# Values as weights and a sum by ones in the windowed attention of a two-layer kernel

**Profile.** One profiled execution on the slowest core, in us unless ns is written; L12 is line 12 of the kernel. 1 busy time (PEld: TensorE's weight loads), 2 busy tenths in 40 slices (PEclk: granted clock), 3 DMA queues, 4 the chain that ended last, 5 costly groups with the idle time before them and its releaser, 6 DMA issues. The chain is left out here.

```text
span 1045.3 us, 20843 instructions
## 1 busy us (share of the span) xinstructions
PE 945.7 (90%) x7850; PEld 648.3 (62%) x7850; DVE 753.5 (72%) x2106; ACT 467.3 (45%) x821; POOL 45.8 (4%) x60
## 2 busy tenths in 40 slices
PE   4589999999999999699999999998999885999996
PEld 2345555555655655436776777675676574888885
DVE  5787878788788778686857666687979753565653
ACT  2056675766666666373343525252525210323231
POOL 8000001010100000000000000000000000000000
PEclk9899999999999999899999999999999966999998
DMA  5452313031322220000000000000000000000000
GB/s 134 108 129 49 60 42 74 33 65 42 55 53 59 49 34 3 2 3 2 2 1 2 1 2 1 2 4 1 1 2 1 1 1 1 1 21 11 22 12 20
DMA packets 34932, 28.85 MB, mean 28 GB/s; under 512 B 5264, under 2 KB 33648, under 8 KB 34832
## 3 DMA queue, kind: packets, MB, share of 16 engines
q1 hardware_dynamic: 34832, 27.52, 11.6%
HBM read 18.10 MB, written 8.45 MB: 25 GB/s over the span
## 5 line engine op out<-in xcount | busy, mean ns | idle before, releaser
L670 DVE TENSOR_REDUCE l_mx<-ps 128x1 f32<-128x512 f32 (+3 forms) x352 | 214.1, 637 | 56.9 <-PE ps L459 55.3
L558 ACT ACTIVATE l_PT<-ps 128x512 f32<-128x512 f32 x320 | 184.9, 596 | 106.8 <-PE ps L483 105.5
L455 PE MATMUL ps<-l_kS,l_qS 128*128 128x256 bf16 (+3 forms) x512 | 127.6, 305 | 14.3 <-DVE l_mx L670 8.7
L479 PE MATMUL ps<-l_qS,l_kS 128*128 128x384 bf16 (+3 forms) x512 | 121.3, 299 | 1.7 <-DMA l_qS<-l_mT 1.7
L455 PEld LDWEIGHTS ps<-l_kS,l_qS 128*128 128x128 bf16 x512 | 45.8, 98 | 77.6 <-DVE l_mx L670 44.4
L497 PE MATMUL ps<-l_PT,l_va 128*32 128x512 f32 (+3 forms) x1024 | 88.7, 442 | 0.2 <-ACT l_PT L558 0.2
L459 PE MATMUL ps<-maskb,identb 128*128 128x128 bf16 (+2 forms) x352 | 86.3, 245 | 0.0
L483 PE MATMUL ps<-maskb,identb 128*128 128x256 bf16 (+1 forms) x320 | 80.4, 251 | 0.0
L1145 PEld LDWEIGHTS ps<-l_lv,l_PT 128*128 128x128 f32 x512 | 65.4, 205 | 20.0 <-issue 17.2
L1145 PE MATMUL ps<-l_lv,l_PT 128*128 128x65 f32 x512 | 67.6, 289 | 2.3 <-issue 1.2
L479 PEld LDWEIGHTS ps<-l_qS,l_kS 128*128 128x128 bf16 x512 | 44.1, 99 | 30.8 <-DMA l_qS<-l_mT 2.5
(11 more groups left out here) (291 smaller groups left out, 1832.1 us busy)
## 6 DMA issues: line engine op xcount, KB each, us to landing
by_feature<-l_part SPq DMA_DIRECT2D x16, 384.0 KB, 2.5
l_qS<-by_feature SPq DMA_DIRECT2D x96, 64.0 KB
l_kS<-by_feature SPq DMA_DIRECT2D x96, 64.0 KB
out_dram<-xs SPq DMA_DIRECT2D x8, 256.0 KB, 2.4
xs<-in_L_attn_x_dram SPq DMA_DIRECT2D x2, 256.0 KB, 2.9
l_PT<-in_L_ffn_wkv_heavy_dram SPq DMA_DIRECT2D x1, 512.0 KB, 5.1
l_qS<-l_mT SPq DMA_DIRECT2D x32, 12.0 KB
w<-in_L_ffn_W_dram SPq DMA_DIRECT2D x2, 256.0 KB, 3.4
```

The lines of the kernel that those rows point to most:

```text
L455: pe.matmul(ps[:, bank, x * N:(x + 1) * N], lhsT=q[:, h, qt * P:(qt + 1) * P], rhs=k[:, h, 0:N], start=x == 0, stop=False)
L479: pe.matmul(ps[:, bank, c:c + N], lhsT=kS[a][:, h, kt * P:(kt + 1) * P], rhs=qS[a][:, h, kt * P:S], start=c == 0, stop=False)
L558: act.activation(PT[:, n % PT_SLOTS, :], ps[:, BANK_S + (b * N_EXP + n) % SLOTS, :], ACT.Exp).then_inc(exped, 1)
L670: dve.tensor_reduce(mx[:, grp % 2, qt, heads[0]:heads[-1] + 1], ps[:, BANKS_MAX[(b * N_MAX + n) % 3], 0:len(heads) * (qt + 1) * P].rearran ...
```

**Old kernel.**

| what | value |
|---|---|
| median of the runs | 1046.36 us |
| the profiled execution's own time | 1047.03 us |
| its span | 1045.3 us |
| TensorE busy | 945.7 us (90%) |
| VectorE busy | 753.5 us (72%) |
| ScalarE busy | 467.3 us (45%) |
| mean granted TensorE clock | 0.962 of full speed |

**Reference program.**

```python
# layer 0
scores = einsum('bhqd,bhkd->bhqk', q, k) / sqrt(hd) + alibi_causal_mask
out = einsum('bhqk,bhkd->bhqd', softmax(scores), v)

# layer 1, light attention, per window of 128 rows
q, k, v = (win(q) * SCALE, win(k), win(v))
attn = softmax(einsum('bwhid,bwhjd->bwhij', q, k), axis=-1)
out = einsum('bwhij,bwhjd->bwhid', attn, v)
out = out.transpose(0, 1, 3, 2, 4).reshape(b, n, HID)
return out @ wo
```

**Change tried.** In a window of layer 1 the values are now the weights (64 columns, two heads beside one another on the array) and the exponentials move, so that the output comes out with features on partitions; two more matmuls with weights of ones put the sum of the exponentials on the same 64 partitions; VectorE takes the reciprocal of the 128x512 sums and multiplies. The turn of the output on TensorE and the copy on ScalarE are gone. The orders of a turn and of the last turn are written anew. In layer 0 the features of queries and keys are ordered (feature, head), so that one transfer lays out several parts; the first batch is laid out in three groups of heads, its second projection uses a bank of its own, the fixed rows of the second buffer come later, the weights of later stages are copied by ScalarE, and the positions of steps are new. In the heavy attention one wait and the extent of a memset change.

```diff
-        lv = [m.sb(f"lv{a}", [P, T, HL, HDL + 1]) for a in range(2)]
+        lv = [m.sb(f"lv{a}", [P, T, HL, HDL]) for a in range(2)]
...
-        rsum = m.sb("rsum", [P, 2, 4])
-        o = m.sb("o", [P, 4, 2, HDL])
+        shares = m.sb("shares", [P, S])
+        ones_k = m.sb("ones_k", [P, HDL])
...
 TensorE, "weigh"
+                        for par in range(2):
+                            ins = pe.matmul(ps[64 * par:64 * par + 64, 3, :], lhsT=ones_k[:], rhs=PT[:, par, :], start=True, stop=True)
+                        ins.then_inc(totalled, 1)
                         for h in range(HL):
                             c, par = divmod(h, 2)
-                            ins = pe.matmul(ps[:, 2 + par, c * (HDL + 1):(c + 1) * (HDL + 1)], lhsT=PT[:, par, c * P:(c + 1) * P],
-                                            rhs=lv[a][:, n, h, :], start=True, stop=True)
+                            ins = pe.matmul(ps[64 * par:64 * par + 64, 2, c * P:(c + 1) * P], lhsT=lv[a][:, n, h, :],
+                                            rhs=PT[:, par, c * P:(c + 1) * P], start=True, stop=True)
                         ins.then_inc(pv_done, 1)
-                    elif name == "turn_out":
-                        pe.wait_ge(o_made, upto(b, T, n + 1))
-                        for c in range(4):
-                            ins = pe.transpose(ps[:, turn_bank(i), c * P:(c + 1) * P], o[:, c, :, :], g.ident[:])
-                        ins.then_inc(o_turned, 1)
...
 ScalarE
-                    elif name == "turn_out":
-                        act.wait_ge(o_turned, upto(b, T, n + 1))
-                        act.wait_ge(y_made, upto(b, T, n))
-                        act.copy(oT[:], ps[:, turn_bank(i), :]).then_inc(oT_made, 1)
...
 VectorE, "weigh"
+                        dve.wait_ge(totalled, upto(b, T, n + 1))
+                        link(dve.reciprocal(shares[:], ps[:, 3, :]))
                         dve.wait_ge(pv_done, upto(b, T, n + 1))
-                        dve.wait_ge(o_turned, upto(b, T, n))
-                        O = ps[:, 2:4, 0:4 * (HDL + 1)].rearrange("p b (c d) -> p b c d", c=4)
-                        link(dve.reciprocal(rsum[:], O[:, :, :, HDL]))
-                        for par in range(2):
-                            ins = dve.tensor_tensor(o[:, :, par, :], O[:, par, :, 0:HDL],
-                                                    rsum[:, par, :].rearrange("p (c a) -> p c a", a=1).to_broadcast([P, 4, HDL]),
-                                                    ALU.mult)
-                        ins.then_inc(o_made, 1)
+                        dve.wait_ge(y_made, upto(b, T, n))
+                        dve.tensor_tensor(oT[:].rearrange("p c q -> p (c q)"), ps[:, 2, :], shares[:], ALU.mult).then_inc(oT_made, 1)
...
-CUTS_END = ("cheb_out", 0)
+CUTS_END = ("local_v", 2)
...
+LAST_ORDER = """
+    scores.0 scores.1 turned_scores.0 pick weigh.0 pick turned_scores.1 scores.2 project_out.0 pick weigh.1 scores.3
+    turned_scores.2 project_out.1 weigh.2 turned_scores.3 pick place.0 project_out.2 weigh.3 place.1 project_out.3
+""".split()
...
 layer 0
-Q_PART = (0, 0, 1, 1, 0, 2)
-K_PART = (0, 1, 0, 1, 2, 0)
+Q_RUNS = ((0, 3), (0, 2), (0, 1))
+K_RUNS = ((0, 2), (0, 2), (0, 1), (2, 1))
...
-        LOADS = 2 * len(Q_PART) + 1
+        LOADS = 1 + len(Q_RUNS) + len(K_RUNS)
...
+FIRST_HEADS = ((0, 4), (4, 8), (8, H0))
...
+        def project_bank(b, n):
+            return BANKS_MAX[0] if (b, n) == (0, 1) else BANK_M
...
+                elif name == "lay_out_first":
+                    sp.wait_ge(stored, upto(0, 32, 32))
+                    for (first, end), landed in zip(FIRST_HEADS, (laid, laid_mid, laid_late)):
+                        lay_heads(a, slice(first, end), landed)
+                elif name == "other_rows":
+                    sp.wait_ge(later_rows_clear, 2)
+                    lay_fixed(1, other_rows_laid)
```

More of the change, by code:

```diff
@@ L19 @@
 EPS = 1e-5
-Q_PART = (0, 0, 1, 1, 0, 2)
-K_PART = (0, 1, 0, 1, 2, 0)
-ROW_POS = HD0 * len(Q_PART)
+Q_RUNS = ((0, 3), (0, 2), (0, 1))
+K_RUNS = ((0, 2), (0, 2), (0, 1), (2, 1))
+ROW_POS = HD0 * sum(count for _, count in Q_RUNS)
 ROW_MAX = ROW_POS + 1
@@ L148 @@
 TURN = 48
[L149 to L166, removed]
+SCORE_STEP, MAX_STEP = 1.2, TURN / N_MAX
@@ new lines @@
+FIRST_HEADS = ((0, 4), (4, 8), (8, H0))
+AT = {
+    "norm 0": -104.4, "norm 1": -88.5, "norm 2": -84.4, "norm 3": -71.7, "turn": -68.4, "project 0": -62.9,
+    "split 0 0": -60.76, "split 0 1": -58, "project 1": -49.4, "split 1 0": -47.16, "split 1 1": -43.8,
+    "logits": -56.8, "hidden": -45.5, "lay_out 0": -39.4, "lay_out 1": -29, "v": -26.9, "max": -21.5, "parts": 1.03,
+    "minus_max": 3.29, "scores": 1.88, "weigh": 3.16, "turn_out": 6.04, "out_turn": 58.5, "out_project": 62.5,
+}
+FIRST_AT = {
+    "project 0": -62.2, "split 0 0": -62.1, "project 1": -62, "split 0 1": -61.9, "split 1 0": -61.8, "split 1 1": -61.7,
+    "lay_out 0": None, "lay_out 1": None, "lay_out_first": -39.5, "other_rows": -39.4,
+}
@@ L167, in l0_batch @@
+def l0_batch(b):
+    at = AT if b else {**AT, **FIRST_AT}
+    for name, u in at.items():
+        if u is not None and name not in ("max", "parts", "minus_max", "scores", "weigh", "turn_out"):
+            name, *index = name.split()
+            yield u, name, *(int(n) for n in index)
     for k in range(N_MAX):
-        yield MAX_FROM + k * MAX_STEP, "max", k
+        yield at["max"] + k * MAX_STEP, "max", k
     for grp in range(GROUPS):
-        last = MAX_FROM + ((grp + 1) * len(MAX_UNITS) - 1) * MAX_STEP
@@ L171, in l0_batch @@
-        yield last + 0.3, "parts", grp
-        yield last + 2.92, "minus_max", grp
+        last = at["max"] + ((grp + 1) * len(MAX_UNITS) - 1) * MAX_STEP
+        yield last + at["parts"], "parts", grp
+        yield last + at["minus_max"], "minus_max", grp
     for u in range(N_EXP):
-        yield SCORES_FROM + u * SCORE_STEP, "scores", u
+        yield at["scores"] + u * SCORE_STEP, "scores", u
         if u % N_GRP in QUAD_ENDS:
-            yield SCORES_FROM + (u + 2.01) * SCORE_STEP, "weigh", quad_of(u)
+            yield at["scores"] + u * SCORE_STEP + at["weigh"], "weigh", quad_of(u)
@@ L177, in l0_batch @@
     for grp in range(GROUPS):
-        yield SCORES_FROM + (N_GRP * (grp + 1) + 3.3) * SCORE_STEP, "turn_out", grp
-    yield 9.8 + TURN, "out_turn"
-    yield 12.2 + TURN, "out_project"
-def l0_steps():
[L185 to L190, removed]
+        yield at["scores"] + N_GRP * (grp + 1) * SCORE_STEP + at["turn_out"], "turn_out", grp
@@ new lines @@
+TAIL_AT = {
+    "row_parts 0": 13, "row_parts 1": 14.5, "row_parts 2": 37, "row_parts 3": 27.5, "row_parts 4": 22,
+    "row_parts 5": 40.5, "row_parts 6": 34, "gates": 32.5, "gate_share": 36, "gate_rows": 35, "row_scales": 42.5,
+    "gate_sum": 40, "gate_flag": 50,
+}
+def l0_steps():
+    start = AT["max"]
+    steps = [(start - 1, 0, "later_weights"), (0.5, 0, "later_loads"), (1.5, 0, "later_factors")]
+    for name, u in TAIL_AT.items():
+        name, *index = name.split()
+        steps.append((TURN * (B - 1) + u, int(index[0]) if index else B - 1, name))
+    steps += [(TURN * b + u, b, *step) for b in range(B) for u, *step in l0_batch(b)]
@@ L248, in layer0 @@
              "wqkv_turned wqkv_made rep_made w_turned moved mb").split())
-        FIRST_LOADS = 7
+        laid_mid, other_rows_laid = m.sem("laid_mid"), m.sem("other_rows_laid")
+        FIRST_LOADS = 6 + HD0
         top = m.sb("top8", [P, B * T, 8])
@@ L265, in _ @@
                 for dst, src in (
-                    (g.bqkv[:], w["L0_attn_b_qkv"].rearrange("(c p) -> p c", p=P)),
+                    *((g.bqkv[HD0 * 2 * d:HD0 * 2 * (d + 1), 0:2], w["L0_attn_b_qkv"][0:2 * P].rearrange("(c h d) -> d h c", h=H0, d=HD0)[d])
+                      for d in range(HD0)),
                     (g.bv[:], w["L0_attn_b_qkv"][2 * P:3 * P].rearrange("(a d) -> a d", a=1).to_broadcast([P, P])),
@@ L281, in _, with lay_fixed, lay_heads @@
             sp.wait_ge(rows_set, 4)
-            for a in range(2):
-                sp.wait_ge((rows_clear, later_rows_clear)[a], 2)
+            def lay_fixed(a, landed):
                 for rows, r, kind in [(kS[a], ROW_POS, 0), (qS[a], ROW_POS, 1)] + [(kS[a], ROW_MAX + c, 2) for c in range(3)]:
-                    sp.dma_start(rows[r:r + 1, :, :], fixed[:, kind:kind + 1, :].to_broadcast([1, H0, S])).then_inc(rows_laid, 16)
+                    sp.dma_start(rows[r:r + 1, :, :], fixed[:, kind:kind + 1, :].to_broadcast([1, H0, S])).then_inc(landed, 16)
+            def lay_heads(a, heads, landed):
+                sp.dma_start(qS[a][ROW_MAX:ROW_MAX + 3, heads, :], none[:].to_broadcast([3, heads.stop - heads.start, S])).then_inc(landed, 16)
+                for rows, side, runs in ((qS[a], 0, Q_RUNS), (kS[a], 1, K_RUNS)):
+                    r = 0
+                    for c, count in runs:
+                        sp.dma_start(rows[HD0 * r:HD0 * (r + count), heads, :],
```

(89 more changed lines are left out.)

**After the run.** Change in run time: +4.1%.

The kernel after the change takes 1089.45 us (median of 4 runs, 1088.37 to 1091.47), beside 1046.95 us for the kernel before in the same measurement: a ratio of 1.0408, 95% interval 1.039 to 1.0426. It is 42.5 us slower.

What follows compares the result with a forecast made beforehand. TensorE was taken to set layer 1's pace, with VectorE becoming the bound in turns with picks. The terms 1046 - 10 + 6 + 21 gave about 1063 us; the prediction was 1061 us, range 1030 to 1085.

Steps and rivals of the forecast that it cites:

- its side: Whole kernel: slower than the kernel before by over 0.2%, chance 0.69.
- the terms of the sum: Whole kernel: layer 0's start -10 us, four turns without picks +6, three with picks +21, last turn about even.
- the long reciprocal on VectorE: Layer 1, each window: reciprocal grows from 8 to 512 elements, 3.1 to 3.3 us; 3 us more per window, 12 per turn.
- The strongest way to the other side: Reciprocal near a plain pass, seven turns save 2 us each, start 10: about 1022 us; faster by over 0.2%, chance 0.27.
- the term for turns without picks: Layer 1, four turns: VectorE 45 us beside TensorE's 45 to 46, each 0 to 3 us longer, +6 in all.
- The turns with picks: Layer 1, three turns: VectorE at 54 us becomes the bound, +7 us each, +21 in all.
- The last two turns: End of layer 1: one turn with picks +7 us; in the last, long reciprocal replaces turn and copy, about even.
- TensorE's new price: Layer 1, per window: sums about 1.1 us, values as much; 0.5 us saved per window, 2 us per turn.
- Layer 0's gain: Layer 0's start: second projection no longer waits, fewer heads and transfers before the first scores; 10 us gained.

**Why the prediction was right in its side and wrong in its size.**

The forecast was 1061 us, 1030 to 1085, and the kernel took 1089.45 us: slower, as forecast, but by 42.5 us instead of about 15. The main cause is the reciprocal of 128x512, which holds VectorE for 3.35 us in each of 32 windows: with a copy of the same shape in its place the kernel took 1005.98 us, 83 us less.

By the stages of the trace, the terms of the sum (about 1063 us) were off by +25.2 us in the four turns without picks, +5.9 in the next two, +5.9 in the last two, +4.7 in the heavy attention, which had no term, and -16.4 before the first of these turns. The last is luck: a gain that was put too low hid a good part of the miss.

**The main cause was named and its price was right.** The prediction named the long reciprocal on VectorE and put it at 3.1 to 3.3 us from the reciprocals of 8 and 32 elements; it took 3.35 us, 107.3 us in all. The strongest way to the other side, that a reciprocal of 512 costs little more than a plain pass, was put at 1022 us: the kernel with the copy is that case, and its 1005.98 us are lower mainly because layer 0 gained more than was put down for it.

**The step that failed is the term for turns without picks.** The prediction said that such a turn has 45 us of VectorE beside 45 to 46 of TensorE and takes 0 to 3 us longer, 6 us for four. The four took 31.2 us longer (193.0 to 224.2; 193.0 also with the old layer 1 behind the new layer 0). VectorE's busy time was foretold well: 45 us per turn, measured 179.3 in the four. The reckoning compared sums of busy time and took nearly all of VectorE's idle time as usable. Most of it was not: each engine goes through one fixed list, so a long step on VectorE delays every later VectorE step, and TensorE, in its own fixed order, stops at the first that it needs. Moving the reciprocal behind the multiply, where no one reads its result, took away the wait for the output (25.7 to 2.0 us in six turns) and still gave 1109.05 us, with a copy on the path as well and TensorE waiting for other VectorE steps instead. With the reciprocal on half of the sums the four turns took 8.5 us more than with the copy, for 16.5 us of VectorE; with the whole another 27.7 us, for 22.9. VectorE was then busy 179 of 224 us: 80%, and yet it set the pace. With the orders of the turns as before the change the kernel still took 1083.18 us, so the new orders are not the main cause; whether an order made for the long reciprocal would hide more of it was not tried.

**What was left out is the clock.** In the four turns without picks TensorE was granted 1.00 before the change, with the copy, and with half the reciprocal, where it was idle for 11.6 of 196.5 us. With the whole it was idle for 29.1 of 224.2 us, the clock was 0.95 on average, and the same matmuls took 195.1 us instead of 184.9. In the next two turns it was 0.90 instead of 0.98. In the last two it was 0.84, where it had been 0.80 before, so no clock was lost there. The prediction counted TensorE at its old clock. How much of the loss is the clock's own was not measured apart from the waits.

**The turns with picks were right in kind, too small in size.** They were said to become bound by VectorE, +7 us each. Turns 4 and 5 took 19.9 us longer together, 10 each, and from the copy to half and on to the whole reciprocal each added microsecond of VectorE cost 1.01 and 0.94 us there. The last two turns, put at +7 and even, took 12.9 us longer.

**TensorE's new price was right, the gain from it smaller than forecast.** Sums and values were put at 2.2 us per window and took 2.3 (73.4 us / 32), against 2.8 before. A turn was to save 2 us by it; with the copy, where VectorE does not hold it up, the four turns without picks took 188.0 us instead of 193.0, 1.25 us less each, and the next two 99.4 instead of the 98.6 that they took with the old layer 1 behind the new layer 0.

The two sums on the two halves of the columns finished together in 1.08 us, where one 512-column matmul on the whole array takes 1.02. The Trainium skill's page TensorEngine Tiling (Array Packing), under Theoretical Speedup, gives a speedup of up to 2x where the small dimension is at most 64; the trace agrees, with 0.54 us for each of the two sums.

**Layer 0's gain was mis-sized.** It was put at 10 us, at the start alone. The first scores came 7.4 us earlier (41.1 to 33.7), but the batches from there on also took 14.4 us less (399.6 to 385.2), and the stretch from them to the first whole turn 4.6 us less (46.0 to 41.4). With layer 1 put back the kernel took 23.6 us less than before. What in the new positions shortened the batches was not tried; in the trace TensorE's waits for the maxima of layer 0 fell from 8.7 to 1.4 us.

**What to carry to other kernels.**

Price an elementwise step by its operation as well as its size: a division that moves from one element per row and head to one per output element can cost more than the matmuls that it frees. And do not set the idle time of one engine against new work on it when the engines run fixed lists that feed each other at each step: here, with VectorE 74% busy, half of the first added work was paid for in time, and all of the next and more, with TensorE's lower clock beside it. Before a change of layout is judged as a whole, replace its suspected step by a plain pass of the same shape: here the whole change was 40 us faster than the kernel before with a copy, about 24 of them from layer 0, and 42 us slower with the reciprocal.

**What the runs showed of the hardware.**

VectorE's reciprocal goes on at about the same rate up to 512 elements: 206 ns for 8 and 353 ns for 32, 6.1 ns per element, then 1754 ns for 256 and 3354 ns for 512 from PSUM, 6.25 ns per element, and 3342 ns for 512 from SBUF, while a copy of 512 from PSUM took 687 ns. The multiply took 419 ns for 256 and 691 ns for 512, 1.06 ns per element, so an element of a reciprocal costs about as much as six of a multiply.

The Trainium skill's page VectorE: DVE Perf Modes, under First, the fixed hardware budget, says that a reciprocal runs as an iterative divide in hardware with a repeat count of 8. Read as eight passes, which the page does not say, an estimate by it and the trace's 1.06 ns is 8.5 ns per element; the measured 6.25 ns decides.

With the whole reciprocal TensorE waited 25.7 us for the window's output in the first six turns, 15 times, up to 3.4 us at a time. The granted clock, 1.00 (2.4 GHz) in nearly all of these turns before the change, had means from 0.86 to 0.99 in them, as parts of the turns ran at 1.2 GHz: in one turn the eight transposes that followed shortly on waits of 2.07 and 2.30 us took 1.95 us, the first of them at 0.50, and 1.04 us in two windows where they followed on no such wait.
